# A software pipeline over 20 steps, written out against a hardware loop with gated waits

## The chip, the cores and the metric

The kernel runs on one core of one Trainium2 chip. The metric is the time of one execution in microseconds (us), as the device reports it. Of the kernel before there are three runs: 536.82 (the median), 535.73 and 537.63 us.

## The reference

The program takes x and a context ctx, both 64 sequences of 64 tokens of 128 numbers, and passes x through four residual blocks. B, S and C are 64, 64 and 128; every block starts with a layer norm (mean and variance over the 128 numbers).

```python
x = x + tanh(g_xattn[0]) * performer(layernorm(x), ctx, ctx, random_features)   # A: causal linear attention, 16 heads of 8, 32 features
x = x + tanh(g_ffn[0])   * rwkv_ffn(layernorm(x), W_r, W_k, W_v, mu_r, mu_k)    # B: token shift, sigmoid(r) * (relu(k)^2 @ W_v)
x = x + tanh(g_xattn[1]) * gated_attention(ctx, layernorm(x), w_kv, w_q, w_la, w_proj, b_proj, att_weight)
                                                                               # C: softmax, and a second softmax of gate * attention, mixed
x = x + tanh(g_ffn[1])   * bitnet_ffn(layernorm(x), w_gate, w_up, w_down)       # D: activations quantized to 8 bits, weights to -1, 0, 1
```

All sequences are alike and independent of each other, but for one maximum over all of ctx, which is found ahead of the first group.

## The kernel before

The 64 sequences are worked on in NG = 16 groups of four (256 tokens, two tiles of 128 rows). Each group goes through five stages, a to e: a makes the norm A, the transposes and the random features; b the causal attention of block A; c the token-mix block and the queries, keys and scores of block C; d the two softmaxes of block C and its output; e the quantized block D. The groups are staggered: in step m, group m is in stage a, group m-1 in stage b, and so on to group m-4 in stage e. That makes NG + 4 = 20 steps, m = 0 to 19.

Nothing is planned by a tool. Each engine has a `step(a, b, c, d, e)` that lists its operations of all five groups in an order written out by hand, and `run(eng, step, late)` emits it for all steps. Each small function in a step first waits on semaphores and then issues its operations, which count other semaphores up. All waits are for totals since the start, such as `g.k * 2 + 2`, where g.k is the number of the group; `at` (L52) leaves a wait out where its value is a number that is not positive. `at_ends` (L57) emits its wait only where g.k is a plain integer. The tensor queue uses it for waits that other waits already imply in the steady state. In the kernel before g.k is always an integer, so all of them are emitted.

Names that matter in what follows:

- TensorE: `features` (L1317 to L1321) makes the random features, `weights0` (L1338) the causal weights, 64 products as 128 instructions in a call, `out0` (L1354) the output of block A, `scores` (L1421), `turn` (L1430) transposes, `outA` and `outB` (both L1463) the outputs of the two softmaxes, `ffn0_in` (L1376, L1377), `rows_BT` (L1367), `ffn_gu` (L1534), `ffn_down` (L1547) and `ffn_dn` (L1560). Its step begins with `outA(d, 0)`, `ffn0_in(c)`, `weights0(b, 0)` and ends with `turn1(c, 0)`, `turn1(c, 1)`, `rows_BT(b)`, `features(a, 1)`.
- ScalarE: two exponentials (L594, L595) on the features, softmax exponentials (L631, L642) and copies out of PSUM.
- GpSimd: `ftp` (L385), two additions of a small number to the features for which `weights0` waits; `ve` and `rs` (L334, L338), one over the standard deviation; `Zn` (L408, L416); `xq` (L427) and `hq` (L432), the rounding steps.
- VectorE: `bn_stats` (L844) and `bn_aggr` (L849), `causal` (L941), maxima and differences of the softmax (L981, L987) and the rest.
- SyncE: `load` (L250, L252) brings x and ctx of a group, `keys_spread` (L263) issues 16 transfers from SBUF to SBUF for the keys, `store` (L256) the output. In a step they stand in the order load, keys, store.

Buffers that pass from stage to stage exist twice, and g.p = g.k % 2 chooses one.

Of the kernel before, what the change touches and what calls it, by code (L numbers as in the profile page):

```python
# [38 lines left out]
def build(nc, x, ctx, g_xattn, g_ffn, feats, W_r, W_k, W_v, mu_r, mu_k,  # L39
# [17 lines left out]
    def at_ends(eng, g, s, value):  # L57

        if isinstance(g.k, int):
            at(eng, s, value)  # L60

    with es:
# [148 lines left out]
        class Group:  # L211
            def __init__(self, k, p, half):
                self.k, self.p, self.half = k, p, half
                self.first = k == 0
# [7 lines left out]

        STAGES = 5
# [4 lines left out]
        STEPS = NG + STAGES - 1  # L228

        def run(eng, step, late=None):  # L230

            for m in range(STEPS):
                step(*place(m))
                if m == 1 and late:
                    late()

# [50 lines left out]
        def _(pool):  # L287
# [52 lines left out]
            def veA(g):  # L340

                at(pool, s("mvA"), g.k * 2 + 2)
                var_eps("A")
# [6 lines left out]
            def veB(g):  # L350

                at(pool, s("mvB"), g.k * 2 + 2)
                var_eps("B")
# [6 lines left out]
            def veC(g):  # L360

                at(pool, s("mvC"), g.k * 2 + 2)
                var_eps("C")
# [6 lines left out]
            def veD(g):  # L370

                at(pool, s("mvD"), g.k * 2 + 2)
                var_eps("D")
# [6 lines left out]
            def ftp(g, w):  # L380

                at(pool, s("fe"), g.k * 4 + 2 + 2 * w)
                for t in range(2):
                    f = ft[:, t, 2 * w:2 * w + 2, :]
                    pool.tensor_scalar(f, f, EPS_K, 1.0, ALU.add, ALU.mult).then_inc(s("ftp"), 1)  # L385
# [38 lines left out]
            def quant_int(g):  # L424

                at(pool, s("xm"), g.k * 2 + 2)
                pool.tensor_scalar(xq[:, :, :], xm[:, :, :], -MAGIC, 1.0, ALU.add, ALU.mult).then_inc(s("xq"), 1)  # L427

            def ffn_round(g, u):

                at(pool, s("hmg"), g.k * 2 + 1 + u)
                pool.tensor_scalar(hq[u][:, :], hmg[u][:, :], -MAGIC, 1.0, ALU.add, ALU.mult).then_inc(s("hq"), 1)  # L432
# [328 lines left out]
        def _(v):  # L761
# [100 lines left out]
            def mvA(g):  # L862

                at(v, s("stA"), g.k * 2 + 2)
                aggr("A")
# [11 lines left out]
            def mvB(g):  # L877

                at(v, s("stB"), g.k * 2 + 2)
                aggr("B")  # L880
# [11 lines left out]
            def mvC(g):  # L892

                at(v, s("stC"), g.k * 2 + 2)
                aggr("C")
# [11 lines left out]
            def mvD(g):  # L907

                at(v, s("stD"), g.k * 2 + 2)
                aggr("D")  # L910
# [319 lines left out]
        def _(pe):  # L1230
# [72 lines left out]
            def features(g, w):  # L1303

                at_ends(pe, g, s("WT"), g.k * 4)
                if w == 0:
                    at(pe, s("Vc"), g.k * 2)
                    at(pe, s("csq"), g.k + 1)
                    at(pe, s("kT"), g.k)
                    at(pe, s("qcT"), g.k + 1)  # L1310
                elif w == 1:
                    at_ends(pe, g, s("Vc"), g.k * 2)
                    at_ends(pe, g, s("kT"), g.k)
                    at(pe, s("fe"), g.k * 4 + 2)
# [9 lines left out]
            def weights0(g, u):  # L1324
# [3 lines left out]
                if u == 0:  # L1328
                    at_ends(pe, g, s("WT"), g.k * 4)
                    at(pe, s("ftp"), g.k * 4 + 4)  # L1330
                elif u == 1:
                    at(pe, s("WT"), g.k * 4 + 2)
# [10 lines left out]
            def out0(g, u):  # L1343

                at_ends(pe, g, s("gmx"), g.k * 2 + 2)
                if u == 0:
                    at(pe, s("vals"), g.k * 2 + 2)
                    at(pe, s("gate"), g.k * 2)
                elif u == 1:
                    at(pe, s("WT"), g.k * 4 + 4)  # L1350
# [56 lines left out]
            def scores(g, u):  # L1407
# [4 lines left out]
                if u == 0:  # L1412
# [3 lines left out]
                    at(pe, s(f"kX{g.p}"), g.half * 256 + 256)  # L1416
                elif u == 1:
                    at(pe, s("ls"), g.k * 2 + 1)
# [48 lines left out]
            def outA(g, u):  # L1467
# [9 lines left out]
                at(pe, s("F"), g.k * 4 + 2 + 2 * u)  # L1477
                out1(g, u, ET1[u], 0, "oA")

            def outB(g, u):  # L1480
# [7 lines left out]
                at(pe, s("S"), g.k * 4 + 2 + 2 * u)  # L1488
# [173 lines left out]
```

## Time and profile before

| what | before |
|---|---|
| median of three runs | 536.82 us (535.73 to 537.63) |
| the profiled execution, its own time | 536.82 us |
| its span, from first to last instruction | 535.0 us |
| instructions in the span | 18867 |
| TensorE products / loads of weights / VectorE / ScalarE / GpSimd instructions | 7511 / 7540 / 1372 / 769 / 415 |
| mean granted clock of TensorE | 0.966 of full |

Times in the rows below are microseconds from the start of the span unless they are marked ns. Engines are PE (TensorE's products), PEld (its loads of weights, which overlap PE), DVE (VectorE), ACT (ScalarE), POOL (GpSimd) and SP (SyncE); a q behind the name is the engine's queue, which handles semaphore, register and branch instructions itself. "L385" is line 385 of the kernel. The releaser behind an arrow is what ended an idle time; "issue" is idle time that ended without any wait that the profile shows. The ends of products are modelled, so a busy TensorE is not one at its peak.

### The profile page before, as it was taken

What the parts mean: (1) busy time and instruction counts of PE and PEld (TensorE: products, weight loads), DVE (VectorE), ACT (ScalarE), POOL (GpSimd) and SP (SyncE); (2) the same over time, 40 slices, a digit from 0 to 9 for tenths busy, and PEclk for the clock granted to TensorE, in tenths of its full rate; (3) what the DMA queues carried; (4) which work ended last, traced back from release to release, by engine and by line L of the source; (5) the groups of instructions that cost most, each with busy time, mean ns of one, the idle gap of its engine ahead of it and who ended that gap; (6) DMA issues with size and microseconds to landing.
All of it is one profiled execution on the core that took longest, in us unless ns stands there. A gap on an engine that the chain in (4) does not pass through costs nothing.

```text
span 535.0 us, 18867 instructions
## 1 busy us (share of the span) xinstructions
PE 445.9 (83%) x7511; PEld 335.3 (63%) x7540; DVE 415.1 (78%) x1372; ACT 372.3 (70%) x769; POOL 300.7 (56%) x415
## 2 busy tenths in 40 slices
PE   0467588989999999999999999999999999877632
PEld 0355456767676767676868676767676767554521
DVE  3521368498989898998989898989898989898634
ACT  1423646587878787978787878787878787776532
POOL 4322035556666667575848584848485766563620
PEclk9999999899999999999999999999999999989765
DMA  7601010100101010101010101101010100000000
GB/s 169 146 2 37 6 32 11 34 9 2 46 10 45 9 45 10 43 12 42 11 42 13 40 15 29 26 20 35 10 42 3 50 4 22 2 21 12 2 10 11
DMA packets 35109, 15.14 MB, mean 28 GB/s; under 512 B 12496, under 2 KB 34896, under 8 KB 35024
## 3 DMA queue, kind: packets, MB, share of 16 engines
q1 hardware_dynamic: 32528, 12.79, 9.6%
q10 hardware_dynamic: 2496, 1.14, 0.9%
q8 instruction: 62, 1.02, 0.8%
q14 instruction: 23, 0.19, 0.1%
HBM read 9.73 MB, written 2.10 MB: 22 GB/s over the span
## 4 chain that ended last, share of the span: by engine, by line
PE 61%; ACT 13%; DVE 9%; POOL 8%; issue 5%; SPq 3%; DMA 1%; POOLq 0%
PE TP L1430 10%; PE MC L1463 8%; PE FP L1338 7%; PE MA L1354 6%; PE FP L1317 4%; POOL ft L385 3%; ACT ft L594 3%; ACT ft L595 3%; PE FP L1321 3%; PE FP L1319 3%; PE SP L1421 2%; ACT E L631 2%; PE SP L1534 2%; DVE WT L941 2%; PE FP L1280 2%
## 5 line engine op out<-in xcount | busy, mean ns | idle before, releaser
L1463 PEld LDWEIGHTS MC<-Vc,ET 128*64 128x64 f32 x2048 | 66.8, 140 | 28.0 <-issue 26.2
L385 POOL TENSOR_SCALAR ft<-ft 128x512 f32<-128x512 f32 x64 | 39.5, 617 | 74.2 <-ACT ft L595 70.6
L1463 PE MATMUL MC<-Vc,ET 128*64 128x25 f32 x2048 | 73.1, 220 | 3.2 <-ACT ET L636 2.3
L408 POOL TENSOR_TENSOR Zn<-E,rsh 128x1024 f32<-128x1024 f32 x32 | 60.9, 1902 | 11.3 <-DVE rsh L1001 11.1
L416 POOL TENSOR_TENSOR Zn<-Zn,Gs 128x1024 f32<-128x1024 f32 x32 | 60.8, 1902 | 3.1 <-DVE Gs L1012 1.6
L642 ACT ACTIVATE ET<-TP 128x512 f32<-128x512 f32 x64 | 38.0, 596 | 27.3 <-PE TP L1430 27.3
L941 DVE TENSOR_TENSOR WT<-FP,mask 128x512 f32<-128x512 f32 x64 | 43.4, 680 | 15.7 <-PE FP L1338 15.6
L1338 PE MATMUL FP<-ft 32*64 32x64 f32 x2048 | 39.6, 228 | 15.3 <-POOL ft L385 10.5
L1338 PEld LDWEIGHTS FP<-ft 32*64 32x64 f32 x2048 | 35.9, 141 | 23.3 <-issue 18.3
L981 DVE TENSOR_REDUCE mx<-SP 128x16 f32<-128x1024 f32 x32 | 39.0, 1219 | 6.6 <-PE SP L1421 6.5
L636 ACT ACTIVATE ET<-TP 128x512 f32<-128x512 f32 x64 | 38.0, 597 | 7.2 <-PE TP L1430 6.3
L1430 PE MATMUL TP<-ident,E 128*128 128x128 f32 x256 | 36.9, 278 | 5.7 <-ACT E L631 5.5
L432 POOL TENSOR_SCALAR hq<-hmg 128x512 bf16<-128x512 f32 x32 | 19.7, 617 | 38.3 <-ACT hmg L677 38.3
L1430 PE MATMUL TP<-ident,Zn 128*128 128x128 f32 x256 | 40.3, 295 | 1.1 <-POOL Zn L416 1.1
L594 ACT ACTIVATE ft<-FP 128x512 f32<-128x512 f32 x32 | 19.1, 597 | 29.6 <-PE FP L1321 24.5
L993 DVE TENSOR_REDUCE emn<-E 128x16 f32<-128x1024 f32 x32 | 38.8, 1212 | 1.1 <-ACT E L631 0.3
L667 ACT ACTIVATE thG<-SP,sg 128x512 f32<-128x512 f32 x32 | 22.0, 687 | 24.3 <-DVE kh L1064 13.9
L987 DVE TENSOR_TENSOR SL<-SP,mx 128x1024 f32<-128x1024 f32 x32 | 38.9, 1214 | 0.1
L1354 PE MATMUL MA<-Vb,WT 128*64 128x25 f32 x1024 | 37.2, 222 | 0.5 <-DVE WT L941 0.4
L1354 PEld LDWEIGHTS MA<-Vb,WT 128*64 128x64 f32 x1024 | 34.0, 143 | 5.5 <-issue 5.4
L1421 PE MATMUL SP<-kX,QT 64*64 64x512 f32 x256 | 34.8, 614 | 1.5 <-DVE SL L987 1.0
L1430 PEld LDWEIGHTS TP<-ident,E 128*128 128x128 f32 x256 | 28.0, 141 | 10.5 <-issue 8.3
(195 smaller groups left out, 1158.4 us busy)
## 6 DMA issues: line engine op xcount, KB each, us to landing
Cd<-in_ctx SPq DMA_DIRECT2D x32, 128.0 KB, 2.9
kX<-kT SPq DMA_DIRECT2D x256, 8.0 KB
X<-in_x SPq DMA_DIRECT2D x16, 128.0 KB, 2.3
call<-in_ctx SPq DMA_DIRECT2D x4, 512.0 KB, 9.5
out_x<-X SPq DMA_DIRECT2D x16, 128.0 KB, 1.9
wffn<-in_L_ffn_w_gate ACTq DMA_DIRECT2D x1, 256.0 KB, 4.3
wffn<-in_L_ffn_w_up ACTq DMA_DIRECT2D x1, 256.0 KB, 4.7
wffn<-in_L_ffn_w_down ACTq DMA_DIRECT2D x1, 256.0 KB, 6.7
```

The lines of the kernel that those rows point to most:

```text
L385: pool.tensor_scalar(f, f, EPS_K, 1.0, ALU.add, ALU.mult).then_inc(s("ftp"), 1)
L408: pool.tensor_tensor(z, E1[u][:, :].rearrange("p (h m) -> p h m", m=64), rsh[u][:, :].unsqueeze(2).to_broadcast([P, H, 64]), ALU.subtract) ...
L416: pool.tensor_tensor(z, z, Gs[u][:, :].unsqueeze(2).to_broadcast([P, H, 64]), ALU.mult).then_inc(s("zn"), 1)
L941: v.tensor_tensor(WT[u][:, b, :, :], FP[:, 512 * b:512 * b + 512].rearrange("p (c l) -> p c l", l=64), mask[:, :].unsqueeze(1).to_broadcas ...
L981: v.tensor_reduce(mx[u][:, :], SP_[:, :].rearrange("p (h m) -> p h m", m=64), op=ALU.max, axis=AX.X)\
L987: v.tensor_tensor(SL[u][:, :].rearrange("p (h m) -> p h m", m=64), SP_[:, :].rearrange("p (h m) -> p h m", m=64), mx[u][:, :].unsqueeze(2) ...
L993: v.tensor_reduce(emn[u][:, :], E1[u][:, :].rearrange("p (h m) -> p h m", m=64), op=ALU.min, axis=AX.X)\
L1338: last = mm(FP[64 * x:64 * x + 64, 512 * rb + c:512 * rb + c + 64], ft[32 * r:32 * r + 32, 1, i, b:b + 64], ft[32 * r:32 * r + 32, 0, i, b ...
L1354: last = mm(MA[64 * j:64 * j + 64, c:c + 25], WT[u][:, q % 2, 4 * j + q // 2, :], Vb[:, 2 * u + j, q, 0:25], start=True, stop=True)
L1421: last = mm(SP_[64 * j:64 * j + 64, 512 * hh:512 * hh + 512], QT[64 * hh:64 * hh + 64, 2 * u + j, :], kX[g.p][64 * hh:64 * hh + 64, 2 * u ...
L1430: last = pe.transpose(TP[:, c:c + P], src[:, c:c + P], ident[:, :])
L1463: last = mm(MC[64 * j:64 * j + 64, c + 32 * q:c + 32 * q + 25], weights[:, q, 64 * j:64 * j + 64], Vc[g.p][:, 2 * u + j, q, 0:25], start=T ...
```

## The change

`run` no longer writes all 20 steps out. Steps 0 to 5 and 16 to 19 are written out as before; steps 6 to 15 become a hardware loop of five turns with two steps in its body, so that g.p is still known when the program is built. In the loop g.k is an expression of the loop's register i, so waits compare with values that are computed at run time, the DRAM addresses of loads and stores too, and `at_ends` emits nothing. `cap` returns its value unchanged there. `Group.first` is adapted.

A helper `gate_at` takes the place of `at` at 12 waits of a step on TensorE, 9 on GpSimd and 4 on VectorE, in the steps outside of the loop too: it waits and then counts up a semaphore that nobody waits for (`pool_passed`, `dve_passed`, `pe_passed`), so that the wait is not attached to the operation that follows. Where the diff is cut, `veB` to `veD` and `mvB` to `mvD` change as `veA` and `mvA` do.

```diff
@@ -58,6 +58,12 @@
         if isinstance(g.k, int):
             at(eng, s, value)
+
+    def gate_at(eng, s, value, passed):
+
+        if not isinstance(value, int) or value > 0:
+            eng.wait_ge(s, value)
+            eng.sem_inc(passed, 1)
     with es:
@@ -211,7 +217,7 @@
         class Group:
             def __init__(self, k, p, half):
                 self.k, self.p, self.half = k, p, half
-                self.first = k == 0
+                self.first = isinstance(k, int) and k == 0
         def group(k):
             return Group(k, k % 2, k // 2) if 0 <= k < NG else None
@@ -219,20 +225,31 @@
         def place(m):
             return [group(m - t) for t in range(STAGES)]
+
+        def loop_place(i, q):
+
+            return [Group(i * 2 + (q - t), (q - t) % 2, i + (q - t) // 2) for t in range(STAGES)]
         STAGES = 5
         CST = 13
         CSTV = 4
         EARLY = 9
         SETUP = 17
-        STEPS = NG + STAGES - 1
+        LOOP = (6, NG)
+        START = list(range(LOOP[0]))
+        END = list(range(LOOP[1], NG + STAGES - 1))
         def run(eng, step, late=None):
-            for m in range(STEPS):
+            for m in START:
                 step(*place(m))
-                if m == 1 and late:
+                if m == START[1] and late:
                     late()
+            with eng.Fori(LOOP[0] // 2, LOOP[1] // 2) as i:
+                for q in range(2):
+                    step(*loop_place(i, q))
+            for m in END:
+                step(*place(m))
         def cap(value, most):
             return min(value, most) if isinstance(value, int) else value
@@ -339,7 +356,7 @@
             def veA(g):
-                at(pool, s("mvA"), g.k * 2 + 2)
+                gate_at(pool, s("mvA"), g.k * 2 + 2, s("pool_passed"))
                 var_eps("A")
             def rsA(g):
...
@@ -379,7 +396,7 @@
             def ftp(g, w):
-                at(pool, s("fe"), g.k * 4 + 2 + 2 * w)
+                gate_at(pool, s("fe"), g.k * 4 + 2 + 2 * w, s("pool_passed"))
                 for t in range(2):
                     f = ft[:, t, 2 * w:2 * w + 2, :]
                     pool.tensor_scalar(f, f, EPS_K, 1.0, ALU.add, ALU.mult).then_inc(s("ftp"), 1)
@@ -423,12 +440,12 @@
             def quant_int(g):
-                at(pool, s("xm"), g.k * 2 + 2)
+                gate_at(pool, s("xm"), g.k * 2 + 2, s("pool_passed"))
                 pool.tensor_scalar(xq[:, :, :], xm[:, :, :], -MAGIC, 1.0, ALU.add, ALU.mult).then_inc(s("xq"), 1)
             def ffn_round(g, u):
-                at(pool, s("hmg"), g.k * 2 + 1 + u)
+                gate_at(pool, s("hmg"), g.k * 2 + 1 + u, s("pool_passed"))
                 pool.tensor_scalar(hq[u][:, :], hmg[u][:, :], -MAGIC, 1.0, ALU.add, ALU.mult).then_inc(s("hq"), 1)
             def step(a, b, c, d, e):
@@ -861,7 +878,7 @@
             def mvA(g):
-                at(v, s("stA"), g.k * 2 + 2)
+                gate_at(v, s("stA"), g.k * 2 + 2, s("dve_passed"))
                 aggr("A")
             def nbA(g):
...
@@ -1307,11 +1324,11 @@
                     at(pe, s("Vc"), g.k * 2)
                     at(pe, s("csq"), g.k + 1)
                     at(pe, s("kT"), g.k)
-                    at(pe, s("qcT"), g.k + 1)
+                    gate_at(pe, s("qcT"), g.k + 1, s("pe_passed"))
                 elif w == 1:
                     at_ends(pe, g, s("Vc"), g.k * 2)
                     at_ends(pe, g, s("kT"), g.k)
-                    at(pe, s("fe"), g.k * 4 + 2)
+                    gate_at(pe, s("fe"), g.k * 4 + 2, s("pe_passed"))
                 strips = [(32 * i, 512 * (i % 2), i) for i in (2 * w, 2 * w + 1)]
                 for r, o, i in strips:
                     mm(FP[:, o:o + 256], Rf[r:r + 32, i, :], qcT[r:r + 32, 0:256], start=True, stop=True)
@@ -1327,9 +1344,9 @@
                 at_ends(pe, g, s("kT"), g.k)
                 if u == 0:
                     at_ends(pe, g, s("WT"), g.k * 4)
-                    at(pe, s("ftp"), g.k * 4 + 4)
+                    gate_at(pe, s("ftp"), g.k * 4 + 4, s("pe_passed"))
                 elif u == 1:
-                    at(pe, s("WT"), g.k * 4 + 2)
+                    gate_at(pe, s("WT"), g.k * 4 + 2, s("pe_passed"))
                 for j in range(2):
                     for i in range(4):
                         b, c = 64 * (2 * u + j), 64 * (4 * j + i)
@@ -1345,9 +1362,9 @@
                 at_ends(pe, g, s("gmx"), g.k * 2 + 2)
                 if u == 0:
                     at(pe, s("vals"), g.k * 2 + 2)
-                    at(pe, s("gate"), g.k * 2)
+                    gate_at(pe, s("gate"), g.k * 2, s("pe_passed"))
                 elif u == 1:
-                    at(pe, s("WT"), g.k * 4 + 4)
+                    gate_at(pe, s("WT"), g.k * 4 + 4, s("pe_passed"))
                 for q in range(8):
                     for j in range(2):
                         c = 256 * u + 32 * q
@@ -1413,9 +1430,9 @@
                     at_ends(pe, g, s("ls"), g.k * 2)
                     at_ends(pe, g, s("mx"), g.k * 2)
                     at(pe, s("QT"), g.k + 1)
-                    at(pe, s(f"kX{g.p}"), g.half * 256 + 256)
+                    gate_at(pe, s(f"kX{g.p}"), g.half * 256 + 256, s("pe_passed"))
                 elif u == 1:
-                    at(pe, s("ls"), g.k * 2 + 1)
+                    gate_at(pe, s("ls"), g.k * 2 + 1, s("pe_passed"))
                 for hh in range(2):
                     for j in range(2):
                         last = mm(SP_[64 * j:64 * j + 64, 512 * hh:512 * hh + 512], QT[64 * hh:64 * hh + 64, 2 * u + j, :],
@@ -1474,7 +1491,7 @@
                     at_ends(pe, g, s("out"), g.k * 2 - 2)
                     at(pe, s("Gs"), g.k * 2 + 1)
                     at(pe, s("n1"), g.k * 2 + 1)
-                at(pe, s("F"), g.k * 4 + 2 + 2 * u)
+                gate_at(pe, s("F"), g.k * 4 + 2 + 2 * u, s("pe_passed"))
                 out1(g, u, ET1[u], 0, "oA")
             def outB(g, u):
@@ -1485,7 +1502,7 @@
                 elif u == 1:
                     at(pe, s("n2"), g.k * 2 + 1)
                 at_ends(pe, g, s("out"), g.k * 2 - 2)
-                at(pe, s("S"), g.k * 4 + 2 + 2 * u)
+                gate_at(pe, s("S"), g.k * 4 + 2 + 2 * u, s("pe_passed"))
                 out1(g, u, ET2[u], 256, "oB")
             def project_T(g):
```

## Rows read from the trace of the kernel before

**Rows 1.** The page, part 1: busy time (share of the span) and instructions of each engine.
```profile
PE 445.9 (83%) x7511; PEld 335.3 (63%) x7540; DVE 415.1 (78%) x1372; ACT 372.3 (70%) x769; POOL 300.7 (56%) x415
```

**Rows 2.** Stretch: us, busy (x instructions) of PE, PEld, DVE, ACT, POOL; granted clock; DMA.
```profile
115.44:142.98 27.54, 26.05 (x469) 19.83 (x471) 24.53 (x85) 22.37 (x48) 18.15 (x24) 1.00 0.08 23
...
363.25:390.79 27.54, 26.05 (x468) 19.82 (x471) 24.52 (x84) 22.37 (x48) 18.15 (x24) 1.00 0.11 27
...
460.00:535.00 75.00, 44.15 (x499) 30.16 (x500) 50.03 (x152) 39.04 (x74) 30.18 (x38) 0.78 0.04 10
```

**Rows 3.** Waits from 115.44 to 418.48 us: us in total, times, longest us.
```profile
PE FP L1338 <- POOL ft L385: 6.2, 11, 0.6
PE TP L1430 <- ACT E L631: 3.7, 11, 0.3
PE SP L1534 <- issue: 3.5, 22, 0.2
PE FP L1338 <- DVE WT L941: 2.4, 11, 0.2
```

**Rows 4.** Timeline, the end of one step: start, us, engine, line, operation, [idle before].
```profile
220.32 0.70 POOL L338 TENSOR_TENSOR rs_D<-ve_D,mhalf 128x2 f32<-128x2 f32 x1
222.21 2.06 SPq L252 DMA_DIRECT2D Cd<-in_ctx  x2
222.22 0.60 PE L1321 MATMUL FP<-csq,Nh 32*128 32x256 f32 x4
222.82 1.12 PE L1463 MATMUL MC<-Vc,ET 128*64 128x25 f32 x32
223.35 0.68 ACT L595 ACTIVATE ft<-FP,nkst 128x512 f32<-128x512 f32 x1
224.12 1.31 POOL L385 TENSOR_SCALAR ft<-ft 128x512 f32<-128x512 f32 x2 [3.10 <-ACT ft L595]
224.42 0.60 PE L1377 MATMUL MA<-xM_k,WkT 128*128 128x256 f32 x2
225.58 0.64 PE L1338 MATMUL FP<-ft 32*64 32x64 f32 x28 [0.56 <-POOL ft L385]
```

**Rows 5.** Semaphore instructions by queue, whole span, one step, 0.4 us; then GpSimd's moves.
```profile
L55 POOLq EVENT_SEMAPHORE  x34: 17/17/43, 11.3 to 501.5; - x34
...
L55 PEldq EVENT_SEMAPHORE  x51: 51/51/547, 198.8 to 225.5; - x51
...
L55 PEldq EVENT_SEMAPHORE  x3: 51/51/51, 202.2 to 202.4; - x3
...
L300 POOLq MOVE  x2: 29/29/29, 1.9 to 2.0; - x2
```

**Rows 6.** Timeline of GpSimd in the last steps.
```profile
518.63 0.40 POOL L427 TENSOR_SCALAR xq<-xm 128x256 bf16<-128x256 f32 x1 [3.18 <-ACT xm L654]
526.17 0.62 POOL L432 TENSOR_SCALAR hq<-hmg 128x512 bf16<-128x512 f32 x1 [7.14 <-ACT hmg L677]
```

**Rows 7.** DMA: the instruction queue of TensorE; median us from issue to landing.
```profile
q8 instruction: 62, 1.02, 0.8%
...
X<-in_x SPq DMA_DIRECT2D x16, 128.0 KB, 2.3
wffn<-in_L_ffn_w_gate ACTq DMA_DIRECT2D x1, 256.0 KB, 4.3
```

**Rows 8.** First wait behind `features`; SyncE's issues and the readers of their data.
```profile
L55 PEldq EVENT_SEMAPHORE  x1: 51/51/51, 221.3 to 221.3; - x1
...
196.07 11.71 SPq L263 DMA_DIRECT2D kX<-kT  x16
201.73 0.47 DVE L844 BATCH_NORM_STATS2 st_A<-X 128x6 f32<-128x128 f32 x2
213.90 1.09 PE L1421 MATMUL SP<-kX,QT 64*64 64x512 f32 x8
...
Cd<-in_ctx SPq DMA_DIRECT2D x32, 128.0 KB, 2.9
```

More of the change, by code:

```diff
@@ L350, in veB @@
             def veB(g):
-                at(pool, s("mvB"), g.k * 2 + 2)
+                gate_at(pool, s("mvB"), g.k * 2 + 2, s("pool_passed"))
                 var_eps("B")
@@ L360, in veC @@
             def veC(g):
-                at(pool, s("mvC"), g.k * 2 + 2)
+                gate_at(pool, s("mvC"), g.k * 2 + 2, s("pool_passed"))
                 var_eps("C")
@@ L370, in veD @@
             def veD(g):
-                at(pool, s("mvD"), g.k * 2 + 2)
+                gate_at(pool, s("mvD"), g.k * 2 + 2, s("pool_passed"))
                 var_eps("D")
@@ L877, in mvB @@
             def mvB(g):
-                at(v, s("stB"), g.k * 2 + 2)
+                gate_at(v, s("stB"), g.k * 2 + 2, s("dve_passed"))
                 aggr("B")
@@ L892, in mvC @@
             def mvC(g):
-                at(v, s("stC"), g.k * 2 + 2)
+                gate_at(v, s("stC"), g.k * 2 + 2, s("dve_passed"))
                 aggr("C")
@@ L907, in mvD @@
             def mvD(g):
-                at(v, s("stD"), g.k * 2 + 2)
+                gate_at(v, s("stD"), g.k * 2 + 2, s("dve_passed"))
                 aggr("D")
```

## The prediction

> **What bounds the kernel now.** I read the page's busy shares first, then busy time by step, the chain of waits, and single steps in the timeline. TensorE is busy for 83% of the span and VectorE for 78% [rows 1]. From 115.44 to 390.79 us ten steps follow each other at an even 27.54 us (the first and the last are shown), and TensorE is busy for 26.05 of each at the full granted clock, the 2.4 GHz level [rows 2]; the later steps thin out, and the clock falls to a mean of 0.78 of full in the last 75 us, when TensorE idles. All ten steps that go into the loop (m = 6 to 15) are of the steady kind: m = 6 begins near 143 us, m = 15 ends near 418.5 us. A steady step of TensorE has 27.54 - 26.05 = 1.49 us of idle time, and the waits over eleven steps say what ends it [rows 3]: 0.56 us each on GpSimd's `ftp`, 0.33 on ScalarE's exponential, 0.22 on VectorE's `causal`, twice 0.16 on "issue". The order of time shows the loop of dependences that closes a step [rows 4]: features at 222.22 on TensorE, two exponentials on ScalarE to 224.03, two GpSimd additions to 225.43, then the next `weights0` at 225.58. Beside it TensorE has only `outA` and `ffn0_in` to do. So what counts is what lengthens this ring, or what makes TensorE's queue late where it is not waiting for data.
>
> **Waits that the loop drops.** `at_ends` emits nothing when g.k is not an integer. I count 62 such waits in a full step of the tensor queue, and 58 made by `at` or `gate_at`; one step shows 51 semaphore instructions on TensorE's queue, up to two waits in each [rows 5]. Each is recorded with 51 ns, but three of them start between 202.2 and 202.4 us [rows 5], so one takes the queue about 0.1 us. Nearly all of that lies under running matmuls. It lies open where the groups before are short: ahead of `ffn_gu` u=0, whose matmul follows three of them and shows 0.16 us of "issue", and ahead of `rows_BT`, inside the ring. One or two instructions fewer at these two places give 0.2 us a step, x10 = -2.0 us. Bounds: 0, if all of it is covered, and -4.7 us, if both gaps of 0.16 and some 0.15 at `rows_BT` go in all ten steps.
>
> **Register arithmetic that the loop adds.** In the loop each wait compares with a value made from i: k*2+2 with k = 2i+q-t. That is at most one register instruction or so for each of the 58 values in a step of TensorE, if the intermediate products are kept. The trace shows none on TensorE; the nearest row is the semaphore instruction at 0.1 us in the queue, while GpSimd's moves are recorded with 29 ns against its 17 for a wait [rows 5]. So up to 5.8 us more of queue time in a step of 27.5, of which the dropped waits pay 2 to 3 back. The queue can do it while TensorE works or waits for data; it can't behind bursts that it only just keeps ahead of, as after a `weights0` (128 instructions in 1.16 us). I take 0.2 us a step, +2.0 us; bounds 0 and half of it open, 2.9 us x10 = +29. VectorE, ScalarE and GpSimd issue 84, 48 and 24 instructions in 27.5 us [rows 2] and run ahead of their data, so their arithmetic is taken at nothing; without that cover VectorE's small instructions would pay some 0.05 to 0.1 us each.
>
> **The gates.** A gate puts a wait with an increment in an instruction of its own: 12 in a step on TensorE, 9 on GpSimd, 4 on VectorE, in the unrolled steps too. On TensorE the wait that matters stands mostly in a separate instruction already: the last of them in the step starts at 225.5 [rows 5], just ahead of `weights0` at 225.58, and data-bound groups lose nothing. Queued behind a gate on VectorE are `bn_aggr` and the small operations after it, for which GpSimd's rstd waits; behind one on GpSimd the addition for which TensorE waits. Today GpSimd starts 0.09 us after ScalarE's exponential ends (223.35 + 0.68 = 224.03, start at 224.12) [rows 4]. With the gate the instruction is only sent on after the wait. No row has that; from below it is 0, from above the 0.1 us of a queue instruction, and I take 0.07. On the ring that is one a step in some 13 steady steps, 0.9 us. In the last four steps and the first three the kernel is a line of latencies: `xq`, `hq` and others of the gated operations are waited for with GpSimd idle (3.18, 7.14 us) [rows 6]. I count 30 gates on that line, x0.07 = 2.1. Together +3.0 us; bounds 0 and +6.
>
> **The jump back.** range(3, 8) runs five times, so each engine jumps back four times. TensorE's instructions come in as packets: queue 8 shows 62 over the kernel, 1.02 MB, 16 KB each [rows 7], that is 256 instructions of 64 bytes, about one packet for every 256 executed. A body of two steps is 2 x 939 [rows 2] plus waits, near 2,000 instructions, eight such packets. Nothing in the trace says that code already run is kept, and the even pace of the packets looks like a stream. If the head of the loop has to be brought in anew, the price is that of a transfer from command to landing: 2.3 us for x [rows 7], 2.9 for ctx [rows 8], 4.3 for one of 256 KB [rows 7]; I take 2.5, near x's. The queue has finished the step when the first wait of the next `outA` runs, 221.3 [rows 8]. Then 0.1 for the branch, 2.5 for the code and 0.6 for six register and wait instructions: `outA` starts at 224.55 instead of 222.79 [rows 4]. `outA` and `ffn0_in` take 2.23 us (222.79 to 225.02), so `weights0` comes at 226.78 instead of 225.58: 1.2 us late, the rest is hidden by the GpSimd wait. x4 = +4.8 us; with 2.9 us it is 1.6 each, with 4.3 it is 3.0 each, +12; with code in place, 0.
>
> The Trainium skill, "Runtime: NRT & Kernel Launch", Instruction fetch mechanics, says that code is brought in in sequence, in blocks of 256 instructions, and that a taken branch to a target outside the resident blocks stalls until the target's block is there; the packet size agrees with the trace, the stall no run has shown yet. Against it "Advanced Engine Details and Errata", Control Flow Timing, has about 108 ns for a compare-and-branch: by that alone four jumps would be an estimated 0.4 us, not 4.8.
>
> The other engines jump too. ScalarE and VectorE have several instructions of 0.3 to 1.2 us still queued there, GpSimd is free from 221.02 to 224.12 [rows 4], so 2.5 us is hidden; beyond 3 us GpSimd would be late. SyncE must issue x and ctx after the jump, now done at 222.21 + 2.06 = 224.27 and landed some 2.9 us later [rows 4, 8]; VectorE reads x at 201.73 + 27.54 = 229.27, so 2.1 us of cover. The 16 kX transfers (11.71 us) end near 236, and the scores need them at 213.9 + 27.54 = 241.4 [rows 8], over 3 us of cover after landing. A jump of 2.5 us and the DRAM addresses of four transfers from registers just use that up; I add nothing.
>
> **Sum.** -2.0 + 2.0 + 3.0 + 4.8 = +7.8 us. The profiled execution took 536.82 us with a span of 535.0; it is itself the median of the three runs, so 536.8 + 7.8 = 544.6 us.
>
> **The rivals.** (1) The queue of TensorE becomes the bound: register instructions at more than one to a value, or waits that no longer share an instruction, lie open behind every short group. 58 values at two instructions is 11.6 us more of queue time a step; at 2 to 3 us of it open the loop loses 20 to 30, 565 us. For it: TensorE has only 1.49 us of idle time a step. Against: the separate waits of today cost it 5 us of queue time and show only 0.32 us of "issue". (2) The other side, faster: the dropped waits are worth their full bound of 4.7 us, since the ring runs through `rows_BT`, and the jumps and gates together cost under 3; 536.8 - 4.7 + 1.5 = 533.6 us. The place is TensorE's queue between the exponential at 218.8 and `weights0`; it decides when a jump costs less than 1.3 us, so that the wait for GpSimd hides it. For it: the 0.56 us of slack and 1.49 us of idle. Against: only the 0.16s are rows. (3) The change does nothing that can be measured: the head of the loop is in place when the jump comes, registers and dropped waits cancel, and the gates leave +1: 537.5 us. This is where the page's 108 ns would lead. For it: eight blocks is not much. Against: the steady stream of packets.
>
> **Chances.** Forecast (+2 to +16 us) 0.56, its own range 539 to 553. Rival 1 (more than +16) 0.14, rival 2 0.14, rival 3 0.16. Within 0.3% is 1.6 us either way, about what a measurement of this kernel can tell from no change. Slower is the forecast with rival 1, 0.70; same is rival 3, 0.16; faster is rival 2, 0.14. The range 534.5 to 562 leaves out the lower part of rival 2 and the upper half of rival 1.
>
> **What would show it.** In the profile after: TensorE's packets go on at eight or so for each turn; every second step is longer by 1 to 2 us, with the gap of TensorE ahead of `outA` (L1463) or of `weights0`, and the steps between stay at 27.5. If all ten steps grow alike, register arithmetic is the cause and rival 1 holds; if steps shrink to 27.2, rival 2. ScalarE-to-GpSimd at `ftp` going from 0.09 to 0.16 us shows the gate. The tail after 418 us longer by 1 to 2 us shows the gates there. SyncE's transfers landing after VectorE's `st_A` wants them would prove the cover there wrong. Wrong altogether would be a time under 535 or over 562.

## The result and the profile after

The changed kernel takes 560.5 us (median of four runs, 555.53 to 562.09), the kernel before 537.23 beside it (535.73 to 541.5): a ratio of 1.040, 95% interval 1.031 to 1.050. The forecast was 544.6 us. The direction held, and so did the stated range of 534.5 to 562, by 1.5 us at its upper end. The forecast's own range of 539 to 553 did not, and the loss is 23 us where the forecast had 8. The profiled execution took 562.33 us with a span of 560.6, 25.6 more than the span of before, and is the one read here. In the changed file the lines are shifted: `weights0` is L1355, `outA` and `outB` L1480, `features` L1334 to L1338, `ftp` L402, `turn` L1447, `gate_at` L65 and L66, the loop L248.

The page of the kernel after, part 1, answers to [rows 1]. The products are the same 7511; TensorE is busy for 7.4 us more.

```profile
PE 453.3 (81%) x7511; PEld 343.8 (61%) x7540; DVE 416.8 (74%) x1372; ACT 372.7 (66%) x769; POOL 300.9 (54%) x415
```

Stretches of the kernel after, cut within 0.1 us of where `weights0(b, 0)` starts, with the columns of [rows 2]: one written-out step, the first of the loop, then the eight steps behind it in which the four jumps lie, those eight together, and the last 75 us.

```profile
145.01:172.78 27.77, 26.05 (x468) 19.96 (x471) 24.83 (x83) 22.25 (x48) 18.03 (x25) 1.00 0.10 26
172.78:200.34 27.56, 26.05 (x468) 19.95 (x471) 24.70 (x84) 22.35 (x49) 18.16 (x25) 1.00 0.10 27
200.34:231.93 31.59, 27.16 (x472) 20.79 (x476) 25.82 (x85) 22.41 (x48) 19.60 (x25) 0.96 0.11 25
231.93:259.84 27.91, 26.40 (x470) 20.31 (x471) 23.48 (x82) 22.41 (x48) 16.73 (x25) 0.98 0.10 24
259.84:292.43 32.59, 27.78 (x472) 21.39 (x476) 25.79 (x85) 22.40 (x48) 19.59 (x25) 0.92 0.10 25
292.43:320.75 28.32, 26.82 (x470) 20.67 (x471) 23.45 (x82) 22.41 (x48) 16.74 (x25) 0.97 0.09 24
320.75:353.14 32.39, 27.77 (x472) 21.39 (x476) 25.80 (x85) 22.40 (x48) 19.60 (x25) 0.93 0.11 24
353.14:381.79 28.65, 27.14 (x469) 21.00 (x471) 23.46 (x82) 22.41 (x48) 16.73 (x25) 0.96 0.09 24
381.79:414.04 32.25, 27.59 (x472) 21.39 (x476) 25.81 (x85) 22.40 (x48) 19.42 (x25) 0.95 0.10 24
414.04:441.54 27.50, 26.05 (x470) 19.89 (x471) 23.46 (x82) 22.36 (x48) 16.93 (x25) 1.00 0.10 25
200.34:441.54 241.20, 216.71 (x3745) 166.83 (x3761) 197.07 (x665) 179.19 (x378) 145.34 (x193) 0.96 0.10 24
...
485.60:560.60 75.00, 41.93 (x463) 29.03 (x458) 48.91 (x147) 37.78 (x71) 29.28 (x36) 0.77 0.04 10
```

The kernel before over its eight steps of the same groups:

```profile
198.04:418.48 220.44, 208.55 (x3744) 158.59 (x3761) 196.15 (x666) 178.90 (x377) 145.19 (x192) 1.00 0.10 26
```

So the ledger of the span is short. Up to `weights0` of the fifth group +2.0 us (142.98 to 145.01); the eight steps with the jumps +20.8 (241.20 - 220.44); the three other steps up to 469.31 +0.5; the tail behind the last `weights0` +2.3 (91.29 against 88.98). The first of these is not firm: a kernel below whose code is that of before up to this point (the first one under "The dropped waits") reaches it at 145.11. The first step of the loop lasts 27.56 us, like before. Every second step, with a jump near its end, lasts 31.6 to 32.6. The one behind a jump lasts 27.5 to 28.7: longest, at 28.3 and 28.7, where the granted clock is still low in its first microseconds (means of 0.97 and 0.96). Of the 20.8 us, 8.2 are TensorE busy for longer with the same products (216.71 against 208.55), at a granted clock with a mean of 0.96 instead of 1.00, and 12.6 are idle time.

The chain of waits of the kernel after (start, us, what) names the idle part. The first three of the four places:

```profile
223.54 0.63 PE FP L1334 x4
225.04 3.60 issue
228.63 1.29 PE MC L1480 x32
...
284.53 3.98 issue
288.51 1.91 PE MC L1480 x32
...
345.44 3.79 issue
```

Between `features`, the last operation of a turn, and `outA`, the first of the next, TensorE stands for 3.6 to 4.0 us and waits for no semaphore. In an ordinary step `outA` follows at once and takes 1.1 us [rows 4]; behind the second jump it takes 1.91, at the lower clock. The waits of TensorE between 145.01 and 441.54 us (us in total, times, longest) put all of it there:

```profile
PE MC L1480 <- issue: 15.2, 4, 4.0
PE FP L1355 <- POOL ft L402: 4.7, 7, 0.7
PE SP L1551 <- issue: 3.2, 20, 0.2
```

Seven waits for `ft` are left at eleven starts of `weights0`: the four jumps cover theirs, 0.65 us each, so the stops cost 15.2 - 2.6 = 12.6 us net, the idle part above. What TensorE's queue does meanwhile stands on the loop's line (durations in ns: least, median, most), here for the kernel after:

```profile
L248 POOLq COMPARE_BRANCH  x5: 40/45/45, 222.7 to 463.9; - x5
L248 PEldq COMPARE_BRANCH  x5: 83/4762/4932, 223.6 to 464.8; - x5
```

The branch of GpSimd takes 45 ns. The same instruction on TensorE takes 4.5 to 4.9 us the four times it is taken, and 83 ns the fifth time, when it falls through. In the instruction queues, against [rows 7]:

```profile
q8 instruction: 71, 1.16, 1.0%
q14 instruction: 15, 0.11, 0.1%
```

TensorE's queue q8 reads 71 packets (62 before), ten in each turn of 1,958 instructions. The first branch starts at 223.60 us, packets start at 223.88 and 224.60 and take 1.3 and 2.0 us, and the branch ends at 228.14. The other three jumps have two packets each as well, and their branches end 1.5 to 2.1 us after the second is there. The queue of the other engines' code, q14, reads nothing between 223 and 467 us: their turns have 57 (SyncE) to 199 instructions (VectorE).

### The profile page after: what moved, and what is told of

Same layout as the page of the kernel before. It is cut to its first block, busy times and chain, and to the rows that moved or that the text cites. A ratio compares the mean times of both kernels' runs of the same rounds, so it can differ in the third digit from the quotient of the medians.

```text
span 560.6 us, 19430 instructions
## 1 busy us (share of the span) xinstructions
PE 453.3 (81%) x7511; PEld 343.8 (61%) x7540; DVE 416.8 (74%) x1372; ACT 372.7 (66%) x769; POOL 300.9 (54%) x415
## 4 chain that ended last, share of the span: by engine, by line
PE 60%; ACT 11%; DVE 10%; issue 10%; POOL 5%; DMA 1%; ACTq 0%; POOLq 0%; DVEq 0%
PE TP L1447 10%; PE MC L1480 9%; PE FP L1355 7%; PE MA L1371 6%; PE FP L1334 4%; PE SP L1438 3%; ACT ft L611 3%; PE FP L1338 2%; PE FP L1336 2%; PE SP L1551 2%; ACT ft L612 2%; ACT E L648 2%; DVE WT L958 2%; PE FP L1297 2%; POOL ft L402 2%
## 5 line engine op out<-in xcount | busy, mean ns | idle before, releaser
L1480 PEld LDWEIGHTS MC<-Vc,ET 128*64 128x64 f32 x2048 | 68.7, 143 | 43.5 <-issue 43.5
L1480 PE MATMUL MC<-Vc,ET 128*64 128x25 f32 x2048 | 75.0, 222 | 19.1 <-issue 15.2
L402 POOL TENSOR_SCALAR ft<-ft 128x512 f32<-128x512 f32 x64 | 39.5, 617 | 74.9 <-ACT ft L612 71.4
L1355 PE MATMUL FP<-ft 32*64 32x64 f32 x2048 | 41.7, 236 | 15.4 <-POOL ft L402 9.9
L1355 PEld LDWEIGHTS FP<-ft 32*64 32x64 f32 x2048 | 37.8, 148 | 24.3 <-issue 24.3
L1447 PE MATMUL TP<-ident,E 128*128 128x128 f32 x256 | 38.4, 285 | 4.1 <-ACT E L648 4.1
L1447 PE MATMUL TP<-ident,Zn 128*128 128x128 f32 x256 | 39.7, 292 | 1.8 <-POOL Zn L433 1.8
L684 ACT ACTIVATE thG<-SP,sg 128x512 f32<-128x512 f32 x32 | 22.0, 688 | 26.3 <-DVE kh L1081 15.1
L1447 PEld LDWEIGHTS TP<-ident,E 128*128 128x128 f32 x256 | 29.0, 145 | 9.7 <-ACT E L648 5.3
```

What stands on the lines that cost most here:

```text
L1355: last = mm(FP[64 * x:64 * x + 64, 512 * rb + c:512 * rb + c + 64], ft[32 * r:32 * r + 32, 1, i, b:b + 64], ft[32 * r:32 * r + 32, 0, i, b ...
L1447: last = pe.transpose(TP[:, c:c + P], src[:, c:c + P], ident[:, :])
L1480: last = mm(MC[64 * j:64 * j + 64, c + 32 * q:c + 32 * q + 25], weights[:, q, 64 * j:64 * j + 64], Vc[g.p][:, 2 * u + j, q, 0:25], start=T ...
```

## The experiments

Each kernel ran in one of three comparisons with the kernel before (medians there 536.15, 537.02 and 537.33 us). My theory after the result: the loss is four stops of TensorE, whose turn doesn't stay in the instruction store, with a fall of the clock behind each, and beside it the gates. Rivals: the jumps of all engines together, a jump as such, and register arithmetic.

**Which engine's loop.** First everything written out, with the gates:

```diff
-            with eng.Fori(LOOP[0] // 2, LOOP[1] // 2) as i:
-                for q in range(2):
-                    step(*loop_place(i, q))
+            for m in range(*LOOP):
+                step(*place(m))
```

> No loop at all: all 20 steps written out as before, with the gated waits of the change in each. Theory A (the unrolled steps of the changed kernel, which are 0.2 to 0.3 us longer each, and its head and tail, together 4 us longer, show the gates): 541 to 543 us. Rival (the gates cost nothing and those 4 us come from the loop's effects on neighbours): 537 us, as before.

Measured: 542.85 us (541.91 to 544.02), ratio 1.013 (1.010 to 1.015). The profile shows steps of 27.86 us from the first steady one on (the longest 28.0) and a tail of 91.15. One of them:

```profile
115.96:143.82 27.86, 26.01 (x468) 19.83 (x471) 24.87 (x84) 22.36 (x48) 18.16 (x25) 1.00 0.08 22
```

The gates alone cost 6.7 us in the medians and 6.8 in the profiled spans: 0.8 ahead of the fifth group, 3.8 over the eleven steps to the last `weights0` (0.32 in most of them), 2.2 in the tail. This is what the first theory expected. The clock stays at a mean of 1.00 over those eleven steps, so its falls in the kernel after come with the loop.

Then TensorE written out, the other four engines in the loop:

```diff
+            if eng is nc.tensor:
+                for m in range(*LOOP):
+                    step(*place(m))
+            else:
                 with eng.Fori(LOOP[0] // 2, LOOP[1] // 2) as i:
                     for q in range(2):
                         step(*loop_place(i, q))
```

> The changed kernel, but TensorE's 20 steps are written out, while the other four engines keep their loops. Theory A: near 541, the gates' 4 to 5 us over the kernel before and nothing from the loops of the others, whose branches are recorded with 40 to 67 ns. Rival B (the jumps of all engines cost): 550 or more. Rival C (SyncE's addresses from registers make loads late): long steps of 1 to 2 us more each, with VectorE's st_A waiting for a DMA.

Measured: 543.58 us (541.31 to 545.97), ratio 1.013 (1.008 to 1.018), steps of 27.86 to 27.89 with two of 28.0 and 28.1: nothing that differs from the one before. Four engines jump, calculate in registers and take DRAM addresses from them for free here.

And its mirror image, with the test `if eng is not nc.tensor`, so that only TensorE loops:

> The reverse: TensorE alone keeps its loop, the other four engines have their 20 steps written out. Theory A: all of the loss, 558 to 562 us, with four steps of 31.5 to 32.6 us. Rival B: less than half of the loss, under 549.

Measured: 556.98 us (556.28 to 560.75), ratio 1.041 (1.036 to 1.046). The steps with a jump last 31.4, 29.4, 30.3 and 32.3. TensorE's branches here, in ns as above:

```profile
L252 PEldq COMPARE_BRANCH  x5: 83/3720/4711, 222.8 to 461.0; - x5
```

The four taken ones take 4.0, 3.3, 3.7 and 4.7 us. The first three read one packet, the fourth two, though nothing in TensorE's code was changed against the kernel after. So TensorE's loop alone brings a loss of 20.8 us beside the 23.3 of the kernel after, the same within the intervals of the two ratios; the median is 1 us below the 558 expected, and two of the four steps are shorter than expected. Why both packets are read at every jump only when the other engines loop too, no run shows.

**A jump, or the code behind it.** In steps 6 to 15 half of the small products of `weights0`, `out0`, `outA` and `outB` are left out, so that TensorE's turn has 1,318 instructions instead of 1,958; semaphores, registers and the jump stay.

```diff
-                    for i in range(4):
+                    for i in range(4 if isinstance(g.k, int) else 2):
...
-                for q in range(8):
+                for q in range(8 if isinstance(g.k, int) else 4):
```

> The changed kernel, where in the loop half of the small products of weights0, out0, outA and outB are left out (output not the reference's), so that a turn of TensorE has about 1,320 instructions instead of 1,958. Theory A with a store of 2,048 instructions that keeps what was run: the branch takes 0.1 us and no packets come during the loop, as for the other four engines now, whose turns have 57 to 199 instructions. Rival: a store that overwrites what was run as soon as a block is left: branch 3.3 to 4.9 us again and five to seven packets a turn.

Measured: 535.1 us in a single run, span 533.4; the output lacks the sums that were left out. The stop is gone. The branches on the loop's line of the shortened kernel:

```profile
L248 PEldq COMPARE_BRANCH  x5: 83/220/247, 221.3 to 439.3; - x5
```

The timeline of its TensorE across the first jump (start, us):

```profile
222.26 0.60 PE L1338 MATMUL FP<-csq,Nh 32*128 32x256 f32 x4
222.86 0.65 PE L1480 MATMUL MC<-Vc,ET 128*64 128x25 f32 x16
```

The branch takes 0.22 us, `outA` starts in the very moment in which `features` ends (222.26 + 0.60 = 222.86), and q8 reads no packet between 221 and 445 us. Its line in the DMA queues, for the whole kernel:

```profile
q8 instruction: 28, 0.46, 0.4%
```

Its control does the same shortened work written out, also without the implied waits in these steps:

> The same shortened work as the looped kernel with half of the small products of weights0, out0, outA and outB left out in steps 6 to 15 (its output lacks those sums), with the gates and without the implied waits in these steps, as there, but all 20 steps written out. The looped one ran a profiled span of 533.4 us, its TensorE branches took 215 to 247 ns and its queue read no instruction packet between 219 and 445 us. Theory one, a jump costs nothing where the turn stays in the instruction store: the written-out kernel has the same span within 2 us (531.5 to 535.5), and its steps in that stretch are 26.3 to 27.9 us as the looped ones. Theory two, a jump costs something by itself besides the read of code (an emptied queue, a lower clock behind it): 526 to 529 us, about 1.3 us less for each of four jumps, and all its steps at 26.3 to 26.5 us.

Measured: 537.67 us (533.38 to 542.2), profiled span 534.6. From the first steady `weights0(b, 0)` to the last, eleven steps, it takes 300.4 us, the looped one 298.6. In both, the shortened steps last near 26.3 or near 27.8 us, and each of the longer ones has a fall of the clock in it, five in the looped kernel and six in the written-out one. So neither the jump nor the 34 register instructions in a turn cost anything on TensorE once the code stays. The test has a limit: with half of the small products gone this kernel has more idle time on TensorE, which could hide register work that the full one would show; but the full loop's ordinary steps of 27.56 us are just 27.86 with the gates less the 0.31 of the dropped waits (below), with nothing left for registers.

**Getting the code sooner.** The branch hint of the instruction set at the top of TensorE's turn:

```diff
-            with eng.Fori(LOOP[0] // 2, LOOP[1] // 2) as i:
+            with nc.Fori(LOOP[0] // 2, LOOP[1] // 2, engines=[eng.engine], hint_back_edge=eng is nc.tensor) as i:
```

> The changed kernel with one instruction more: at the top of each turn TensorE's queue is told where its jump back will go. Theory A (TensorE stops at each of the four jumps for code that is brought in only then; the branch is recorded with 4.5 to 4.9 us): the branch falls under 1 us, the four long steps of 31.6 to 32.6 us fall to about 27.6, the granted clock keeps its full level through the loop, and the time falls by 17 to 20 us, to about 542. Rival B (the time is lost by what a turn does, its register arithmetic and gated waits, or by all engines jumping): the long steps stay and the time is within 2 us of the changed kernel.

Measured: 559.39 us (555.9 to 561.0), ratio 1.042 (1.037 to 1.047). Theory A's gain did not come: the stops are shorter, the time isn't by more than the runs scatter. The hint some 125 instructions ahead of the jump instead, at the point where the second step of the turn comes to `features(a, 0)` (for this TensorE's loop is built by hand from a register, a label and a branch, with the same body):

> The changed kernel with the hint of the jump's target moved from the top of the turn to some 125 TensorE instructions ahead of the jump, about 6 us before it. Theory A1 (the early hint only spared one of two packets, because what it brought in was overwritten by the 1,900 instructions behind it): the branch falls from 3.3 to 4.9 us to under 0.3 us, the four long steps to 27.6, the time to 543 to 545 us. Rival A2 (hints do not start a transfer of the target on this chip, the stop is inherent to a jump out of the resident code): branch 3.3 us or more, time 553 to 560.

Measured: 555.82 us (554.77 to 557.69), ratio 1.034 (1.028 to 1.040). And without a hint, but with the head of the loop at the start of a block of instructions (`head_slot={eng.engine: 0}` for TensorE):

> The changed kernel with the first instruction of TensorE's loop put on the first slot of a block of 256. If the stop of 4.5 to 4.9 us is made of two packets, because the head of the loop lies near the end of a block or the last block's successor is brought in first, one goes: branch near 3.3 us, time 4 to 6 us less than the changed kernel. If the 1,958 instructions of a turn are kept when they fill no more than eight blocks, the stop goes altogether: near 543 us. If placement is no matter: 557 to 562.

Measured: 555.39 us (552.69 to 560.86), ratio 1.036 (1.027 to 1.044). TensorE's branches on the loop's line, with the columns as above, in the kernel with the hint at the top:

```profile
L248 PEldq COMPARE_BRANCH  x5: 88/3568/3573, 226.1 to 461.7; - x5
```

In the kernel with the late hint:

```profile
L262 PEldq COMPARE_BRANCH  x5: 88/3057/3669, 222.7 to 455.6; - x5
```

And with the aligned head, where a sixth branch of 0.3 us leads into the loop:

```profile
L248 PEldq COMPARE_BRANCH  x6: 83/3298/3935, 167.7 to 458.0; - x6
```

All three read one packet at a jump, and the mean taken branch is 3.5, 3.3 and 3.6 us, where the kernel after has two packets and 4.8; none comes near zero. But the kernel in which only TensorE loops has neither hint nor aligned head, and it reads one packet at three of its four jumps, with branches of 3.3 to 4.0 us. So these runs don't show that the hint or the placement took the packet away. In all three that packet starts only 0.7 to 1.5 us after the branch does, 1.0 in the mean: the hint didn't bring the read forward, wherever it stood. It was not without effect either. In both kernels with a hint TensorE stops once more, some 6 us behind the fifth branch, the one that falls through and leaves the loop; the kernels without a hint have no stop there. In the chain of waits of the kernel with the hint at the top:

```profile
467.95 1.62 issue
```

With the late hint that stop is 1.9 us. The stop at a jump, in the chain of waits of the kernel with the late hint, is 2.1 to 2.6 us, and the clock still falls behind it (`outA` 1.82 us here, L1498):

```profile
282.76 2.22 issue
284.98 1.82 PE MC L1498 x32
```

**Whose gates.** All steps written out, gates on TensorE only (`pool` and `v` with `at` as before), then on GpSimd and VectorE only (`pe` with `at`):

```diff
-                gate_at(pool, s("fe"), g.k * 4 + 2 + 2 * w, s("pool_passed"))
+                at(pool, s("fe"), g.k * 4 + 2 + 2 * w)
```

> All steps written out, with the 12 gates a step of TensorE and the ordinary waits on GpSimd and VectorE. The kernel with all gates took 542.9 us, 0.33 us a step above the kernel before. Theory one, a gate costs where its own queue is on the path to the next product: TensorE's 12 carry most of it, 541 to 542.5 us, steps of 27.75 to 27.86 us. Theory two, the gates on GpSimd and VectorE carry it, which lie in the ring from the features over the two additions to weights0: 537 to 538.5 us, steps of 27.54 to 27.62 us.

> All steps written out, with the 9 gates a step of GpSimd and the 4 of VectorE and the ordinary waits on TensorE. Theory one, TensorE's gates carry most of the 0.33 us a step: here 537 to 538.5 us, steps of 27.54 to 27.62 us. Theory two, the other engines' gates carry it: 541 to 542.5 us, steps of 27.75 to 27.86 us. Shared equally: 539 to 540.5 us, 27.7 us a step.

Measured: TensorE's gates 540.89 us (ratio 1.008, 1.004 to 1.012), most steps 27.77; the others' 539.18 (ratio 1.001, 0.997 to 1.004), most steps 27.65. Against 27.54 that is 0.23 and 0.11 us, which add up to about the 0.32 of both; the medians, +3.6 and +1.9 us, say the same with less certainty, since the second interval takes in no change. Neither theory holds alone: TensorE's gates carry some two thirds. The one part lies where `weights0` waits for `causal`: TensorE's waits from 145 to 418 us of the kernel with its gates alone,

```profile
PE FP L1354 <- DVE WT L957: 3.3, 10, 0.3
```

against 2.2 us for the same ten waits in the kernel before, 0.11 of the 0.23 us. The other half stays open. The second part lies in the ring. In the kernel after, ordinary step, ScalarE's exponential, the addition, `weights0`:

```profile
257.50 0.68 ACT L612 ACTIVATE ft<-FP,nkst 128x512 f32<-128x512 f32 x1
258.38 1.31 POOL L402 TENSOR_SCALAR ft<-ft 128x512 f32<-128x512 f32 x2 [3.03 <-ACT ft L612]
259.84 1.16 PE L1355 MATMUL FP<-ft 32*64 32x64 f32 x64 [0.67 <-POOL ft L402]
```

The addition starts 0.20 us after the exponential ends at 258.18, where it was 0.09 [rows 4], and TensorE waits 0.67 instead of 0.56.

**The dropped waits.** The kernel before, without gates, all written out, without the implied waits of `at_ends`, some 62 in a step, in steps 6 to 15 (two can share an instruction: TensorE's queue has 463 semaphore instructions in place of 783, 32 fewer in a step):

```diff
-        if isinstance(g.k, int):
+        if isinstance(g.k, int) and not 6 <= g.m < NG:
             at(eng, s, value)
```

> The kernel before, all steps written out, without the 62 implied waits of TensorE in steps 6 to 15 and without gates. My prediction put them at 0.2 us a step (0 to 0.47). The changed kernel's steps without a jump take 27.56 us where gates alone make 27.86, so dropping them with register values in place gives 0.3. Here: steps of 27.2 to 27.3 us and 533 to 535 us if the two effects add; 27.54 and 536 to 537 if the dropped waits only pay back what the gates cost.

Measured: 533.77 us (532.27 to 537.54), ratio 0.994 (0.991 to 0.996), faster than before. The step goes from 27.54 to 27.23 us, as expected if the two effects add:

```profile
172.19:199.42 27.23, 26.06 (x468) 19.77 (x470) 24.52 (x84) 22.27 (x48) 18.15 (x25) 1.00 0.13 34
```

Its waits of TensorE from 145 to 418 us show where:

```profile
PE SP L1534 <- issue: 3.2, 20, 0.2
PE TP L1430 <- ACT E L631: 2.5, 10, 0.3
PE FP L1338 <- DVE WT L941: 0.2, 1, 0.2
```

And those of the kernel before in the same stretch:

```profile
PE TP L1430 <- ACT E L631: 3.3, 10, 0.3
PE SP L1534 <- issue: 3.2, 20, 0.2
PE FP L1338 <- DVE WT L941: 2.2, 10, 0.2
```

The gap that read as a wait for `causal`, 0.2 us a step, was an implied wait in the queue ahead of `weights0`, at least for the most part; another 0.08 was on the transposes of the exponential. The last one, from step 2 to step 17:

> The kernel before, all steps written out, no gates, without the waits of at_ends in steps 2 to 17 instead of 6 to 15 alone, which gave 533.8 us and 27.23 us a step instead of 27.54. If the dropped waits give 0.31 us in each of the further steps that TensorE limits (2 to 5 and 16, 17): 532 to 533 us. If the end is limited by the other engines, so that only the first four count: 532.6 us; if neither counts: 533.8 us.

Measured: 533.02 us (530.67 to 537.0), ratio 0.991 (0.988 to 0.995), steps of 27.23 from the first steady one on; that is the upper end of the 532 to 533 expected. It beats the kernel before and the kernel after and needs neither loop nor gates. That the further six steps bring something over the ten is not shown: 533.02 and 533.77 us lie within each other's spread.

## Why the prediction was right in direction and wrong in size

Point by point, with the terms of the sum:

- **Dropped waits**, forecast -2.0 (0.2 us a step), bounds 0 and -4.7. Measured 0.31 us a step, -3.1 over ten. Right in kind; the places were wrong. I put the gain ahead of `ffn_gu` and of `rows_BT`, and the gaps ahead of `ffn_gu` are 3.2 us in twenty both with and without the waits. The gain lay under names that I had read as data: the wait for `causal` and that for the exponential [rows 3].
- **Register arithmetic**, forecast +2.0, measured nothing that shows. TensorE executes 34 register instructions in a turn of two steps, 17 in a step, not up to 58: the values share most of their arithmetic. The expectation rested on a count of values, without a row. In the same way the upper end of +29 for it was empty.
- **The gates**, forecast +3.0, measured +6.7, beyond the upper end of +6. The mis-sized term is the steady step: 0.07 us for one gate of the ring, where it is 0.11, and nothing for TensorE's twelve, where they take 0.23. "Data-bound groups lose nothing" failed: the wait ahead of `weights0` for `causal` grows by 0.11 us a step. I read that as queue time of the gate ahead of products whose data is only just there; no run shows the reason. The 2.1 us for the first three and the last four steps measured some 3.0 (0.8 ahead of the fifth group, which is within the scatter of that stretch, and 2.2 in the tail).
- **The jumps**, forecast +4.8, measured +20.8 in the profile, beyond the upper end of +12. This is the step that failed. Its kind was right: head of the loop brought in anew, other engines free, packets going on at eight or more in a turn (ten). The size, 1.2 us for each, was 5.2. Two terms were wrong. The transfer was priced at 2.5 us, near the 2.3 of a load of x [rows 7]; the taken branch holds the queue for 4.5 to 4.9, in which two packets are read, and it ends 1.5 to 2.1 us after the second is there. 3.2 us of that come through as idle time. And the sum had no term for the clock: behind every stop it goes to the 1.2 GHz level for 3.4 to 6.8 us, where the kernel before holds 2.4 GHz over the whole stretch [rows 2], and that adds 8.2 / 4 = 2.0 us to each jump. (The ten steps of the loop also lie one step later than the prediction has them: its 142.98 us is where `weights0` of step 5 starts. They are of the same steady kind, so no term hangs on it.)
- **The other engines and SyncE**, forecast nothing, measured nothing (543.58 against 542.85).

The measured terms add up: -3.1 + 6.7 + 20.8 = +24.4 us, beside +25.6 in the profiled spans and +23.3 in the medians. That the time still lay in the stated range is luck: the range reached up to 562 for the lower part of rival 1, not for a jump of this price. Rival 1 had the nearest time, 565, and the loss lies in its class of more than 16 us, but its mechanism is another. If it held, all ten steps would have grown alike; the first of the loop stayed at 27.56, and of those behind a jump only the last stayed (27.50), while the others grew with the low clock. Rival 3 needed the head of the loop to be in place, and the shortened turn shows that it was a real case, only for a shorter body. In rival 2 the dropped waits are worth 3.3 us by the medians (537.02 - 533.77), not 4.7, and a jump costs four times the 1.3 us from which on it was ruled out.

Two rules of the Trainium skill bear on it. "Runtime: NRT & Kernel Launch", Instruction fetch mechanics, says that a taken branch out of the resident blocks stalls until its target is fetched. The trace agrees on TensorE, with 4.5 to 4.9 us. The same section gives TensorE's store as 2,048 instructions and the window of a branch as two pages of 256; here a turn of 1,318, five pages, stays with branches of 0.22 us, and one of 1,958 doesn't although it is under 2,048. The measurement decides: the limit for this kernel lies between the two lengths. "Advanced Engine Details and Errata", Control Flow Timing, has about 108 ns for a compare-and-branch. Here it is 40 to 45 ns on GpSimd, up to 67 on VectorE, 83 on TensorE where it isn't taken and 220 where it is taken with the code in place.

What stays open: why the read starts about 1 us after the branch even with a hint, why some jumps read two packets and others one with the same code, why a turn of 1,958 instructions isn't kept (only two lengths were run), and where half of the 0.23 us of TensorE's gates lies.

## What to carry to other kernels

Before putting the fullest engine into a hardware loop, count the instructions of its turn, and find out on the chip whether the loop's code stays: a single run tells it, by the duration of the taken branch and by whether packets of instructions go on. If it doesn't stay, price each jump as branch plus the clock that a stop of the tensor engine loses, not as one transfer. The other engines looped for free here beside a written-out TensorE. And waits that others already imply aren't free on the queue of an engine that is busy for 95% of a step: leaving them out gave 0.6% over the ten steps of the loop and 0.9% over sixteen, and it is the only part of this change worth keeping.

## What the runs showed of the hardware

- A taken branch costs TensorE 0.22 us with a turn of 1,318 instructions and 3.3 to 4.9 us with one of 1,958 and no hint; on the other engines, with 57 to 199 instructions, 40 to 67 ns.
- A hint for the branch, or a loop head at a block's start, doesn't take the stop away: 3.1 to 3.9 us with one packet at each jump, as at three of four jumps without either (3.3 to 4.0 us) when only TensorE looped. The hint brought a stop of its own, 1.6 to 1.9 us, behind the end of the loop.
- A stop of TensorE of 2.1 to 4.0 us in an otherwise full stretch was followed, at every jump of the five loops with a turn of 1,958 or so, by 3.4 to 6.8 us at the 1.2 GHz level; in the same stretch the written-out kernels with all products hold 2.4 GHz.
- Shortened steps lost the clock without a stop: the written-out one with half of the small products is at 1.2 GHz for 3.4 us six times between 208 and 430 us, and its steps last near 26.3 or near 27.8 us. Leaving a third of TensorE's instructions out bought only 1.2 us a step at best.
